# Two graph layers in one kernel: the softmax mask moves from TensorE to VectorE, pair 0 is only centred ahead of its product with W, and the instruction orders are new

**Profile.** How to read it: one execution, slowest core, us unless ns; L and a number is a source line. 1 busy time by engine, 2 the same in 40 slices (tenths; PEclk the granted TensorE clock), 3 DMA queues, 4 the chain that set the end, 5 groups by cost and what they waited for, 6 DMA issues and landing times. The chain is left out here.

```text
span 131.8 us, 2612 instructions; the slowest of 8 cores (129.6 to 131.8 us)
## 1 busy us (share of the span) xinstructions
PE 124.4 (94%) x816; PEld 100.7 (76%) x816; DVE 92.1 (70%) x279; ACT 85.6 (65%) x218; POOL 85.6 (65%) x118
## 2 busy tenths in 40 slices
PE   4999989999999999999999999999999899999980
PEld 1374437687898999889999899999988677865840
DVE  2657949899829653872473953977889985789790
ACT  7244669999999998688378747559435665241510
POOL 3300720309589989886999879999997895352520
PEclk9999999999999999999999999999999999999997
DMA  3799894000000000000000000000000020000222
GB/s 82 164 295 322 205 325 164 0 5 0 2 0 5 0 0 2 0 5 0 0 0 7 2 0 0 0 5 0 0 0 0 5 80 2 0 0 0 80 79 85
DMA packets 2749, 6.33 MB, mean 48 GB/s; under 512 B 416, under 2 KB 816, under 8 KB 2608
## 3 DMA queue, kind: packets, MB, share of 16 engines
q1 hardware_dynamic: 2736, 6.17, 15.7%
HBM read 5.12 MB, written 1.05 MB: 47 GB/s over the span
## 5 line engine op out<-in xcount | busy, mean ns | idle before, releaser
L448 POOL TENSOR_TENSOR h_lo<-lend,h_hi 128x512 fp32r<-128x512 f32 x16 | 20.5, 1284 | 1.9 <-ACT h_hi L994 1.9
L1155 PE MATMUL ps<-wo_hi,h_hi 128*128 128x256 f32 x64 | 19.5, 304 | 0.0
L1155 PE MATMUL ps<-wo_hi,h_lo 128*128 128x256 f32 x64 | 18.1, 282 | 0.0
L1155 PE MATMUL ps<-wo_lo,h_hi 128*128 128x256 f32 x64 | 18.0, 282 | 0.0
L693 DVE SCALAR_TENSOR_TENSOR lend<-lend,ps 128x512 f32<-128x512 f32 x16 | 10.8, 683 | 9.8 <-POOL lend L455 7.3
L1155 PE MATMUL ps<-at,wv 128*128 128x128 f32 x128 | 17.2, 276 | 0.0
L1155 PEld LDWEIGHTS ps<-at,wv 128*128 128x128 f32 x128 | 15.8, 191 | 0.3 <-issue 0.2
L1138 PE MATMUL ps<-ident_bf 128*128 128x512 bf16 x30 | 11.6, 484 | 1.9 <-POOL ident_bf L402 1.9
L965 ACT ACTIVATE lend<-lend,zm 128x128 f32<-128x128 f32 x32 | 12.4, 397 | 0.1
L1155 PEld LDWEIGHTS ps<-wo_lo,h_hi 128*128 128x128 f32 x64 | 12.2, 191 | 0.0
L1155 PEld LDWEIGHTS ps<-wo_hi,h_hi 128*128 128x128 f32 x64 | 12.2, 190 | 0.0
(11 more groups left out here) (194 smaller groups left out, 355.1 us busy)
## 6 DMA issues: line engine op xcount, KB each, us to landing
xa<-in_all SPq DMA_DIRECT2D x4, 256.0 KB, 8.0
lend<-in_all SPq DMA_DIRECT2D x2, 512.0 KB, 6.9
wo<-in_all SPq DMA_DIRECT2D x1, 1024.0 KB, 12.3
rows_bc<-in_all SPq DMA_DIRECT2D x1, 768.0 KB, 13.0
out<-res SPq DMA_DIRECT2D x3, 256.0 KB, 2.1
l1w_sb<-in_all SPq DMA_DIRECT2D x1, 512.0 KB, 13.4
ffn_sb<-in_all SPq DMA_DIRECT2D x1, 512.0 KB, 14.0
out<-res SPq DMA_DIRECT2D x2, 128.0 KB, 2.5
```

What stands on the lines that cost most here:

```text
L448: pool.tensor_tensor(h2_lo[:, u, :, :].rearrange("p c n -> p (c n)"), h2v[u % 2][:, :], h2_hi[:, u, :, :].rearrange("p c n -> p (c n)").bi ...
L1155: return pe.matmul(out_, lhs, rhs, start=start, stop=stop)
```

**Starting point.**

| | before |
|---|---|
| time, median of 3 | 133.97 us (133.54 to 134.44) |
| time of the profiled execution | 133.58 us |
| its span on the slowest core | 131.8 us (8 cores: 129.6 to 131.8) |
| PE (TensorE) busy | 124.4 us, 94% |
| DVE (VectorE) busy | 92.1 us, 70% |
| ACT (ScalarE) busy | 85.6 us, 65% |
| POOL (GpSimd) busy | 85.6 us, 65% |

**Reference program.**

```python
h = jnp.maximum(layernorm(x), 0.0)
# attention, 4 heads, then once more with one head on the 1024 joined features
Wh = jnp.einsum('bnf,hfo->bhno', h, W_heads)
f1 = jnp.einsum('bhno,ho->bhn', Wh, a[:, :O])
f2 = jnp.einsum('bhno,ho->bhn', Wh, a[:, O:])
e = leaky(f1[:, :, :, None] + f2[:, :, None, :])       # slope 0.01
e = jnp.where(adj > 0, e, -1e9)
g = elu(einsum('bhnm,bhmo->bhno', softmax(e), Wh))
out = elu(gat_one_head(g_joined, adj, W_out, a_out))
x = x + layernorm(relu(out @ w1 + b1) @ w2 + b2 + out) * gamma + beta
h = jnp.maximum(layernorm(x), 0.0)
x = x + deg * (h @ Wi.T + b) + adj @ (h @ Wj.T)        # second layer, W = [Wi, Wj]
```

**Modification.** The mask becomes an fp32 tile and leaves TensorE: `soft_max` and `soft_max2` now add it in the instruction that finds the maximum, one instruction for each head (it writes the negated masked scores back, and the exponential gets scale -1). Pair 0 is centred and clipped at zero on VectorE, without the scale 1/std, which is applied later when its products leave PSUM (`wv_even_scaled`, `wv_odd_scaled`, `cols_scale`). Its scores are computed by columns (`score_cols`) and transposed. w_heads is loaded in four parts instead of two, behind x of pair 1. The low part of W moves from VectorE to GpSimd. b2 of the last pair is added by one bf16 product of three parts instead of two fp32 products. All engines have new orders and PSUM banks.

```diff
-            load_x(pair(0)); load_a_rows(); load_heads(0); load_heads(1); load_x(pair(1)); load_adj(); load_x(pair(2)); load_out(); load_x(pair(3))
+            load_x(pair(0)); load_a_rows(); load_x(pair(1)); load_head(0); load_head(1); load_head(2); load_head(3); load_adj(); load_x(pair(2))
...
+            def heads_low(half):
+                heads = slice(2 * half, 2 * half + 2)
+                pool.wait_ge(wh_hi_ready, half + 1)
+                pool.tensor_tensor(wh_lo[:, :, heads, :], wh[:, :, heads, :], wh_hi[:, :, heads, :].bitcast(F32), ALU.subtract)\
+                    .then_inc(wh_lo_ready, 1)
...
+            def b2_rows_split():
...
+                dve.tensor_copy(b2_parts[0:1, :], b2_bc[0:1, :]).then_inc(b2_split, 1)
...
+                dve.tensor_tensor(b2_rest[0:1, :], b2_bc[0:1, :], b2_parts[0:1, :], ALU.subtract).then_inc(b2_split, 1)
...
+            def center1(p):
+                for b in range(2):
+                    dve.wait_ge(S["x_moments"], p.count(2, b + 1))
+                    dve.tensor_scalar(h[p.e][:, b, :], xa[p.k][:, b, :], a_mv[p.k][:, b, 0:1], 0.0, ALU.subtract, ALU.max).then_inc(centered, 1)
...
+            def cols_scale(p):
+                wait(dve, "cols_done", p)
+                wait(dve, "x_rstd", p)
+                dve.tensor_tensor(f_cols[:, :, :], ps[:, COLS_BANK[p.k][0], 0:4 * H].rearrange("p (b k) -> p b k", b=2),
+                                  a_rs[p.k][:, :].unsqueeze(2).broadcast_to([P, 2, 2 * H]), ALU.mult).then_inc(S["cols_scaled"], 1)
...
+            def wv_odd_scaled(p, u):
...
+                dve.tensor_scalar(wv[p.e][:, b, heads, :], ps[:, WV_BANK[p.k][u], :].rearrange("p (h o) -> p h o", h=2), a_rs[p.k][:, b:b + 1], None,
+                                  ALU.mult).then_inc(S["wv_odd"], 1)
...
             def soft_max(p, b):
...
-                dve.tensor_reduce(zm[p.k][:, b, :], zt[:, b, :, :], X, ALU.max, negate=True).then_inc(S["scores_max"], 1)
+                for hd in range(H):
+                    last = dve.tensor_tensor_reduce(zt[:, b, hd, :], zt[:, b, hd, :], mask[:, :], -1.0, 3.0e38, ALU.add, ALU.min, zm[p.k][:, b, hd:hd + 1])
+                last.then_inc(S["scores_max"], 1)
...
             def soft_max2(p, s=None):
...
-                dve.tensor_reduce(ym[p.k][:, part(s)], yt[p.e][:, part(s), :], X, ALU.max, negate=True).then_inc(part_done("scores2_max", s), 1)
+                for b in range(2) if s is None else (s,):
+                    last = dve.tensor_tensor_reduce(yt[p.e][:, b, :], yt[p.e][:, b, :], mask[:, :], -1.0, 3.0e38, ALU.add, ALU.min, ym[p.k][:, b:b + 1])
+                last.then_inc(part_done("scores2_max", s), 1)
...
                     wait(pe, "ht_copied", p)
-                    for c in range(C):
-                        last = mm(out_, ht_full[p.k][:, c, rows], wh[:, c, heads, :], c == 0, c == C - 1)
+                    for hd in range(2 * half, 2 * half + 2):
+                        if p.is_first():
+                            pe.wait_ge(heads_in[hd], 16)
+                        for c in range(C):
+                            last = mm(out_[:, hd % 2, :], ht_full[p.k][:, c, rows], wh[:, c, hd, :], c == 0, c == C - 1)
...
+            def score_cols(p, bank_free=()):
...
+                for b in range(2):
+                    for c in range(C):
+                        last = mm(ps[:, COLS_BANK[p.k][0], b * 2 * H:(b + 1) * 2 * H], ht_full[p.k][:, c, b * P:(b + 1) * P],
+                                  wa[:, c, :, :].rearrange("p j h -> p (j h)"), c == 0, c == C - 1)
...
             def score_rows(p, bank_free=()):
...
-                    for c in range(C):
-                        last = mm(out_, wa[:, c, :, :].rearrange("p j h -> p (j h)"), ht_full[p.k][:, c, :], c == 0, c == C - 1)
+                    wait(pe, "cols_scaled", p)
+                    for b in range(2):
+                        last = pe.transpose(ps[0:2 * H, ROWS_BANK[p.k][0], b * P:(b + 1) * P], f_cols[:, b, :], ident[:, :])
...
             def scores(p, b, bank_free=()):
...
-                mm(bank.rearrange("p (h m) -> p h m", h=H), ident_bf[:, :], mask_bf[:, :].unsqueeze(1).broadcast_to([P, H, P]), True, False)
-                mm(bank.rearrange("p (h m) -> p h m", h=H), parts, rowsel[:, 0:H, :], False, False)
+                mm(bank.rearrange("p (h m) -> p h m", h=H), parts, rowsel[:, 0:H, :], True, False)
...
             def scores2(p, s=None, bank_free=()):
...
-                mm(both[:, part(s), :], ident_bf[:, :], mask_bf[:, :].unsqueeze(1).broadcast_to([P, len(graphs), P]), True, False)
...
             def ffn_out(p, bank_free=()):
...
-                    for b in range(2):
-                        mm(ps[:, FFN_BANK[p.k][0], b * F:(b + 1) * F], ident[:, :], b2_bc, False, False)
+                    mm(ps[:, FFN_BANK[p.k][0], :].rearrange("p (b o) -> p b o", b=2), rowsel[:, 0, :], b2_parts[:, :].unsqueeze(1).broadcast_to([P, 2, F]), False, False)
...
...
-            warm(12, 0); spread(0); warm(2, 1); spread(1); warm(1, 2); h_transposes(pair(0)); spread(2); spread(3); warm(2, 5); wv_unit(pair(0), 0)
-            wv_unit(pair(0), 1); wv_unit(pair(0), 2); wv_unit(pair(0), 3, bank_free=(("wa_ready", 0, 1),))
-            h_transposes(pair(1), bank_free=(("ht_copied", 0, 1),)); score_rows(pair(0), bank_free=(("wa_ready", 0, 2),))
-            warm(1, 5, bank_free=(("wv_even", 0, 1),)); h_transposes(pair(2)); wv_unit(pair(1), 0, bank_free=(("wa_ready", 0, 3),))
-            wv_unit(pair(1), 1, bank_free=(("wa_ready", 0, 4),)); wv_unit(pair(1), 2, bank_free=(("ht_lo", 1, 1),))
-            scores(pair(0), 0, bank_free=(("wv_even", 0, 2),)); scores(pair(0), 1, bank_free=(("wv_even", 1, 1),))
...
+            warm(12, 0); spread(0); warm(3, 1); spread(1); warm(1, 2); h_transposes(pair(0)); warm(1, 3); spread(2); spread(3); warm(2, 5)
+            wv_unit(pair(0), 0); wv_unit(pair(0), 1); h_transposes(pair(1)); wv_unit(pair(0), 2, bank_free=(("wa_ready", 0, 1),))
+            score_cols(pair(0), bank_free=(("ht_copied", 0, 1),)); wv_unit(pair(0), 3, bank_free=(("wa_ready", 0, 2),))
+            score_rows(pair(0), bank_free=(("wa_ready", 0, 3),)); score_rows(pair(1), bank_free=(("wv_even", 0, 1),))
+            wv_unit(pair(1), 0, bank_free=(("wa_ready", 0, 4),)); h_transposes(pair(2), bank_free=(("ht_lo", 1, 1),))
+            scores(pair(0), 0, bank_free=(("wv_even", 0, 2),)); h_transposes(pair(3), bank_free=(("cols_scaled", 0, 1),))
...
```

More of the change, by code:

```diff
@@ L31 @@
 FULL_OUT = 0
[L35 to L49, removed]
+FFN_BANK = ((4,), (3,), (3,), (2,))
+WV_BANK = ((5, 6, 0, 1,), (4, 5, 0, 7,), (3, 7, 2, 0,), (4, 1, 3, 0,))
+H2_BANK = ((2, 1, 4, 6,), (1, 5, 6, 0,), (1, 2, 6, 5,), (2, 7, 1, 5,))
+H3T_BANK = ((0,), (7,), (7,), (5, 4,))
+HIDDEN_BANK = ((0,), (4,), (5,), (3, 5,))
+HT_BANK = ((2,), (7,), (7,), (2,))
+LAST_BANK = ((2,), (6,), (2,), (6, 5,))
+M_BANK = ((1, 4,), (4, 0,), (1, 3,), (0, 7,))
+OUT_BANK = ((0,), (5,), (2,), (6, 1,))
+PROBS_BANK = ((2, 4,), (5, 1,), (1, 2,), (5, 2,))
+PROBS2_BANK = ((0,), (0,), (4,), (0, 5,))
+ROWS_BANK = ((3,), (5,), (1,), (6,))
+ROWS2_BANK = ((7,), (4,), (2,), (4,))
+SCORES_BANK = ((0, 6,), (3, 6,), (5, 0,), (4, 4,))
+SCORES2_BANK = ((6,), (7,), (0,), (2, 0,))
+COLS_BANK = ((2,),)
 A_BANK = (0, 1, 3, 4)
-WH2_BANK = ((0, 7,), (2, 0,), (4, 5,), (2, 5,))
-SPLIT_FROM = {"ht_hi": FULL, "ht_lo": FULL, "heads_hi": FULL_OUT, "heads_lo": FULL_OUT}
+WH2_BANK = ((7, 3,), (7, 3,), (6, 3,), (7, 6,))
+SPLIT_FROM = {"ht_hi": FULL, "ht_lo": FULL, "heads_hi": FULL_OUT, "heads_lo": FULL_OUT, "h_ready": 1, "x_negated": 1, "x_shift": 1}
 class Pair:
@@ L140, in build @@
         adj_i = sb("adj_i", [P, 2, P], I32)
+        b2_parts = under("b2_parts", [P, F], BF16)
         adj_f = sb("adj_f", [P, P])
-        mask_bf = sb("mask_bf", [P, P], BF16)
+        mask = sb("mask", [P, P], BF16)
         deg = sb("deg", [P, 1])
@@ L354, in load_adj, with load_head @@
                 sp.dma_start(adj_i[:, :, :], adj).then_inc(adj_in, 16)
[L356 to L357 removed]
+            def load_head(hd):
+                sp.dma_start(wh[:, :, hd, :], w_heads[hd, :, :, :]).then_inc(heads_in[hd], 16)
             def load_out():
@@ L518, in _ @@
[L518 to L521, removed]
@@ L529, in _ @@
+            h2_low(pair(3), 1); elu_less(pair(3), 2); hidden_low(pair(1)); elu_less(pair(3), 3); rstd3(pair(0)); add_beta(pair(1)); h2_low(pair(3), 2)
+            h2_low(pair(3), 3); out_less(pair(2)); rstd2(pair(1)); ov_low(pair(2)); scale2(pair(1)); hidden_low(pair(2)); rstd3(pair(1))
+            add_beta(pair(2)); rstd2(pair(2)); add_bias(pair(1)); scale2(pair(2)); rstd3(pair(2)); add_beta(pair(3)); rstd2(pair(3)); rstd3(pair(3))
+            add_bias(pair(2)); add_bias(pair(3))
         @block.vector
@@ L550, in mask_cast @@
                 dve.wait_ge(adj_ready, 1)
-                dve.tensor_scalar(mask_bf[:, :], adj_f[:, :], 0.0, NEG, ALU.is_le, ALU.mult).then_inc(mask_ready, 1)
```

(106 more changed lines are left out.)

213 lines of the change are left out of this document (89 added, 124 removed).

**Forecast.** TensorE was taken to set the pace from about 24 us until the last pair's tail. 133.97 - 2.4 - 0.4, with half a microsecond given back in the tail's longer softmax, gave 131.6 us; range 129.2 to 134.4.

**Outcome.** The kernel now needs 6.5% more time.

| | before | changed |
|---|---|---|
| time, median | 134.06 us (133.54 to 134.44) | 143.19 us (141.86 to 144.57) |
| profiled execution, its time and span | 133.58 us, 131.8 us | 142.68 us, 140.8 us |
| TensorE, VectorE, ScalarE, GpSimd busy | 124.4, 92.1, 85.6, 85.6 us | 126.5, 110.3, 84.3, 89.5 us |

The ratio is 1.065 (95% interval 1.0554 to 1.0747): about 9 us slower. One of the four executions of the changed kernel (144.57 us) ran in a slower state, with a clock of 0.964 on three cores, and the ratio leaves it out. The mask tile stays bf16 on VectorE too, not fp32 as the description of the change says; it is the scores beside it that are fp32.

A forecast was written before the change was run, and what follows sets the result against it.

The forecast's parts named there:

- the price of the masked maximum: Softmax maxima on VectorE: four instructions for one reduction, at most 0.7 us more per graph, 5.6 us in all.
- VectorE's idle time: In the 20 us stretch VectorE has 6.54 us idle, so none of the masked maximum's added time was counted.
- its 92% load: GpSimd, given W's low part, may hold the ELU chain: about 136 us; slower by over 1% overall had 0.16.
- Eleven mask products and two small ones: Mask products removed from TensorE's score banks: 1.6 us at mean spacing, 3.1 and 0.8 us busy; taken as 2.4 us.
- another 0.4 us: On TensorE, b2's bf16 product and pair 0's smaller score product save perhaps 0.4 us more, not all on the path.
- Centring alone: At the start, pair 0's transposes wait behind warm-up and spread products until 8.37 us, so centring frees time nobody waits for.
- pair 0's scores would come earlier: New orders put pair 0's scores ahead of most of pair 1's W products; GpSimd begins earlier, counted as keeping pace.

**Why the prediction was wrong.**

The prediction was 131.6 us, faster; measured was 143.19 us, slower.

**The step that failed: the price of the masked maximum, and that VectorE's idle time would take it up.** It was priced at 0.34 us for each instruction, from one of the same kind with 256 elements, so at most 0.7 us more for each graph, and not counted, since VectorE was idle for 6.54 of 20 us. But that instruction took one source from PSUM, and ran from 8 to 16 us, when GpSimd was busy for 2.23 us in all. The masked maximum takes both from SBUF, and while GpSimd runs an instruction on SBUF it does not get through: 260 ns at least, 1373 at most, 599 in the mean over the 32 of the first attention. These took 17.4 us of VectorE where the eight reductions had taken 5.4: 12 us more, not at most 5.6. One that started at 52.63 us ended at 53.98, just after GpSimd's 1.32 us subtraction that had begun at 52.51.

**Main cause of the outcome, by runs.** With the mask alone moved to VectorE, and all orders as before, the kernel took 145.89 us, 8.3% more. With the same instructions in the same places, but as plain reductions of one source (the mask left out), it took 133.11 us, 0.6% less. By these two ratios the second source is worth some 12 us, with what followed from it: over these maxima the means fell from 503 to 276 ns (32) and from 972 to 280 ns (8), 7.3 and 5.5 us of VectorE. The plain reductions also do without 40 accumulator reads (3.1 us of VectorE together) and the writing back of the scores; what these add to the 12 us is not measured apart. With the mask put back on TensorE in the changed kernel, and the mask tile made early enough, the time was 135.49 us against 143.19. And with the scores read from PSUM instead of SBUF the masked maximum took 259 to 291 ns, none held; that kernel still took 144.49 us, because its banks were freed later, so it shows the mechanism of the durations and not the time.

The Trainium skill, page "SBUF — State Buffer", section "Who interferes with whom", states the same rule: a VectorE instruction with two SBUF inputs contends with a GpSimd instruction that reads SBUF, the one that issues first keeps the shared port pair for its whole length, and `tensor_reduce` never contends on trn2. The traces agree: up to 1373 ns for the masked maximum, at most 289 ns for the reductions of the same size.

**How a delay on an engine that was busy 70% of the span became 9 us.** The maxima stand in VectorE's fixed order ahead of work that others wait for. From 24 to 40 us VectorE was busy 15.54 of 16 us, 12.40 before. In the run with the mask alone, eight maxima filled 5.8 us and TensorE waited 3.90 us for the row split behind them. In the changed kernel two held maxima stand ahead of the instruction that ScalarE waits for 2.41 us, and TensorE waits 1.76 us for a copy (`at`) that stands four exponentials later in ScalarE's order (timeline):

```profile
36.85 1.35 DVE L747 CUSTOM_DVE_ANT_0 lend<-lend,mask 128x128 f32<-128x128 f32 x1
...
38.14 1.36 DVE L747 CUSTOM_DVE_ANT_0 lend<-lend,mask 128x128 f32<-128x128 f32 x1
...
39.43 0.68 DVE L738 SCALAR_TENSOR_TENSOR lend<-lend,ps 128x512 f32<-128x512 f32 x1
...
40.14 0.63 ACT L1054 ACTIVATE h_hi<-lend 128x512 fp32r<-128x512 f32 x1 [2.41 <-DVE lend L738]
...
42.94 0.68 PE L1216 MATMUL ps<-at,wv 128*128 128x128 f32 x4 [1.76 <-ACT at L1137]
```

GpSimd then waited too: with the mask alone moved 9.3 us for the high parts of the hidden features, 1.9 before. (In the changed kernel it waited 11.8 us for the ELU exponentials, 1.9 before; but with the mask put back it still waited 8.8 us there, so most of that belongs to the rest of the change.) So its 92% load, which the prediction named as the danger, eased rather than grew: from 40 to 60 us it was busy 15.12 of 20 us with the mask alone moved, 14.32 in the changed kernel. GpSimd was the danger in another way than feared: by what it kept from VectorE, not by its own lag.

**The gain was mis-sized as well.** Eleven mask products and two small ones were put at 2.4 us; leaving them all out brought 0.8 us in the run with plain reductions, which also carries the added reductions. Which part of the 2.4 us was never there and which those took back is not told apart. Nor is a gain seen for b2, which shared another 0.4 us with the smaller score product of pair 0: with its two fp32 products back the changed kernel took 142.04 us, no more than 143.19.

**What was right.** Centring alone brought little: the transposes of pair 0 moved from 8.37 to 7.92 us. That pair 0's scores would come earlier was right (20.43 us against 24.46), but no run shows that it brought time: with the new start and orders, and the mask back on TensorE, the kernel was still 1.2% slower than before.

**Side causes.** Without the masked maximum the rest of the change still cost 1.2%. The longest wait that its trace shows ahead of the tail is 2.19 us behind the split of b2; the split of b2 alone taken out of the changed kernel gave 142.04 us, not clearly less than 143.19. Whether that wait is the whole 1.6 us stays open; the new orders were not run alone. TensorE's clock has a share in it: all eight cores had that wait, and the five whose clock then fell (0.987 over the span) took 132.6 to 133.9 us, the three that kept 1.000 took 130.3 to 132.4, against 129.6 to 131.8 on all cores before.

In the changed kernel, too, the clock came on top. On the slowest core it fell to 0.50 of full speed from 44 to 48 us, the lower of its two levels (1.2 and 2.4 GHz), after TensorE had waited 1.76 us at 41 us; over the span it was 0.964. Two cores had the same wait and kept 1.000, so what decided it is not shown. Their spans were 137.9 and 138.2 us, against 140.8 on the slowest core: by this estimate the clock is worth 2.6 to 2.9 us of the 9.0 by which the slowest core's span grew, and the rest is there without it.

The profile before had a sign of it. Among the groups of VectorE there stands the scaling of the second attention's probabilities, with two operands in SBUF:

```profile
L720 DVE TENSOR_TENSOR yn<-l1w_sb,yr 128x256 f32<-128x256 f32 x3 | 2.5, 828 | 0.1
```

and in the changed kernel:

```profile
L771 DVE TENSOR_TENSOR yn<-l1w_sb,yr 128x256 f32<-128x256 f32 x3 | 1.3, 424 | 0.1
```

Same instruction, same shape, 828 against 424 ns: about half of the former was waiting. The longest of the three before ran beside a GpSimd instruction (timeline of the kernel before):

```profile
91.45 1.29 POOL L503 TENSOR_TENSOR wo<-xa,rows_bc 128x512 f32<-128x512 f32 x1
...
91.65 1.39 DVE L720 TENSOR_TENSOR yn<-l1w_sb,yr 128x256 f32<-128x256 f32 x1
```

A mean that is twice that of its neighbours of the same size was the row to follow.

**What to carry to other kernels.**

Before work moves to VectorE, look where its sources lie and what GpSimd does at that time: an instruction with two SBUF sources that meets a running GpSimd instruction is priced by what is left of that one (up to 1.3 us here), not by its own 0.29 us. Here half of the 32 kept their price and the mean was 599 ns. With one source in PSUM, or as a plain reduction, all of them kept it. Read the least, median and greatest duration of a line, not only its mean. And idle time of an engine with a fixed order is no credit: what stands behind the delayed instruction waits too.

**What the runs showed of the hardware that was not expected.**

A plain `tensor_scalar` with one fp32 source in SBUF is held up too: its two instructions of 128x256 took 294 ns in the mean before and 1181 ns in the changed kernel, the longer of them 1.33 us beside GpSimd (timeline):

```profile
119.44 1.28 POOL L527 TENSOR_TENSOR lend<-lend,deg_bias 128x512 f32<-128x512 f32 x1
119.55 1.33 DVE L778 TENSOR_SCALAR lend<-lend 128x256 f32<-128x256 f32 x1
```

So are the casts of b2: a cast of 256 elements on one partition took 0.28 us in the changed kernel, and 1.34 us, beside a GpSimd instruction of 1.30 us, in the one with the mask back on TensorE and made early.

The Trainium skill, page "SBUF — State Buffer", section "Who interferes with whom", lists `copy`, `cast` and `tensor_scalar` among those that can take the shared pair when their operands meet the conditions for it. Here the trace agrees, with 1.33 us beside a 1.28 us instruction.
